# A four-level decoder on one core: Level 1's output weights streamed with their means removed, and one variance step moved

## The chip, the core and the metric

The kernel runs on one core of a Trainium2 chip. The metric is the time of the whole program on the device in microseconds (us), given as the median of several runs.

## What is computed

A batch of 32 sequences of 128 tokens with 128 features (`x`) goes through four levels. Every block is followed by a layer norm of the residual sum, here written for Level 0 and Level 1:

```python
x = _layernorm(x + _L0_ffn_ref(x, ...))
x = _layernorm(x + _L1_attn_ref(x, ...))
# _L1_attn_ref, DEPTH = 4 layers:
for i in range(DEPTH):
    x = x + self_attention(layer_norm(x, ln1_g[i], ln1_b[i]), Wq[i], Wk[i], Wv[i], Wo[i], bo[i])
    h = layer_norm(x, ln2_g[i], ln2_b[i])
    x = x + (jax.nn.gelu(h @ W1[i] + b1[i], approximate=False) @ W2[i] + b2[i])
```

A norm subtracts the mean over the 128 features, divides by the deviation, and some norms then apply a gain and a shift. If the stream that enters has mean zero over its features, and each matrix and bias that is added to it has had its own mean over the output features taken away, the sum has mean zero as well, and the subtraction has nothing to do. The three expert mixtures, Level 2 and Level 3 follow Level 1 and end in the same way.

## The kernel before

**Layout.** Features lie on the 128 partitions, tokens along the free axis. The batch is cut into `GROUPS` = 4 groups of 8 sequences, a group into two chains of 4 sequences (512 tokens, one PSUM bank). The chains are named c = 0 (the first) and c = 1 (the second). `sequence` writes the list of steps of each part of the model for each group (norms, attention `mha`, `mlp`, `route`, `combine` and so on). `segments` gathers the norms that stand ahead of a stage into one segment with it.

**Order.** Each engine (TensorE = PE, ScalarE = ACT, VectorE = DVE, GpSimd = POOL, SyncE = SP) has a program of its own, written by the same walk over the segments, and waits for the others on semaphores. Ahead of each stage stands a `front` for each chain: a Python generator that issues one step each time it is stepped. A stage's body steps the next segment's first chain (`then`) twice near its end, `crossing` interleaves what is left of both chains, and the stage after it steps the second chain (`second`). On PE a norm is two steps:

- `centre` (L735 to L748): a matmul with `center` takes the mean away and leaves the centred chain in PSUM. A norm with the mark `centred=True` returns at once: its input has mean zero already.
- `variance` (L752 to L763): waits for the squares from ACT (`square`, L1432), then a matmul with `average` spreads the mean square over the partitions. For a centred norm it first issues `waiting(c, i) + 1` filler matmuls that compute nothing wanted (`fill`, L734): 1 for the first chain, 4 for the second where the norm is the first of its segment.

ACT follows with `inverse_deviation` (Ln at L1441, Exp at L1444), DVE with `apply` (L1795 without gain; L1804 and L1810 with it). A float32 matmul of 512 columns stands in the trace as two instructions, a bf16 filler as one.

**The stages on both sides of the norms in question.** `mha` on PE (from L826): in its last turn (t = 9) it turns the last softmax sums (`turn_spread`, L916), steps the next front once, runs `attend` for the last sequence (fillers, then L942 and L949), steps the front a second time, and projects the second chain (`output`, L962). DVE's last turn is: finish that sequence (`context`, L2119 and L2120), add the second chain's residual (L2130), then `apply` of the first chain. ACT's last turn is: copy the turned sums (`take_spread`, L1590), then `square` and `inverse_deviation` of the first chain. `keyed_mha` is the same with the softmax kept by key; it is used by `L1_xattn`, `L2_a1`, `L2_a2` and `L3_ffn`. `mlp` on PE (L1207 up, L1225 down): two up-matmuls of the first chain, one step of `second`, the other two, four fillers, the second chain's up-matmuls once its norm is done, then the down-matmuls, with a step of `then` after the second and after the fourth of the second chain. ACT runs eight Gelus between two table loads; DVE adds the residuals (L2200).

**Norms of Level 1.** Each layer has `ln1` ahead of the attention and `ln2` ahead of the MLP; `L1_attn_ln` follows the fourth layer. Only `ln1` of layer 0 is marked centred. Level 1's weights do not stay in SBUF: SP streams them, with all other large weights, through four slots (`load_weights`, L2638), each four pieces ahead.

**Start of the program.** A setup block makes the constants and centres some small weights and biases (L589 to L599 on DVE, matmuls L622 on PE). Then SP loads the inputs, writes zeros to `expert_rows` in 36 transfers (L2686) and loads the inputs of groups 1 to 3, before the first streamed weights (L2649).

Of the kernel before, what the change touches and what calls it, by code (L numbers as in the profile page):

```python
# [20 lines left out]
P = 128  # L21
# [15 lines left out]
DEPTH = 4  # L37
# [9 lines left out]
PAIRS = 2 * TOKENS  # L47

# [44 lines left out]
def shared_pieces():  # L93

    out = {"L0_ffn_shared": [("L0_ffn_W1_s", 512), ("L0_ffn_W2_s", 512)]}
    for i in range(DEPTH):
        out[f"L1_{i}"] = [(f"L1_{i}_Wq", 64), (f"L1_{i}_Wk", 64), (f"L1_{i}_Wlin", 128), (f"L1_{i}_Wv", 128),
                          (f"L1_{i}_Wo", 128)]
        out[f"L1_{i}_mlp"] = [(f"L1_{i}_W1", 512), (f"L1_{i}_W2", 512)]
    for a in ("L2_a1", "L2_a2"):  # L100
        out[a + "_qk"] = [(f"{a}_w{k}", 512) for k in "qk"]
        out[a + "_vo"] = [(f"{a}_wv", 512), (f"{a}_li1", 512)]
        out[a + "_mlp"] = [(f"{a}_li{k}", 512) for k in (2, 3)]
    return out


def streamed():

    out, at = [], {}
    column = 0  # L110
    for name, entries in shared_pieces().items():
        at[name] = column
        column += columns(entries)[1]

    def piece(name, g, freed):
        entries = shared_pieces()[name]
        out.append(dict(name=tagged(name, g), group=g, entries=entries, column=at[name], width=columns(entries)[1],
                        freed=freed, block=None))

    def blocks_of(name, glu):  # L120
        width = columns(expert_entries(glu))[1]
        for b in range(BLOCKS):
            out.append(dict(name=f"{name}_b{b}", group=None, entries=[], column=0, width=width, block=(name, b),
                            freed=[("rows", (name, b))]))
# [37 lines left out]
def sequence(part, g):  # L162
# [36 lines left out]
    elif part == 1:  # L199
        e = combine("L0_combine", X)  # L200
        e = norm("L0_ffn_ln", "u", e, X)
        for i in range(DEPTH):
            n = f"L1_{i}"
            y = X if i == 0 else "y"
            e = norm(n + "_ln1", y, e, "hn", g=n + "_ln1", centred=i == 0)
            e = mha(n, "hn", e, y, "y", D=16, mask="causal", linear=True, bo=n + "_bo")
            e = norm(n + "_ln2", "y", e, "hn", g=n + "_ln2")
            last = i == DEPTH - 1
            e = mlp(n + "_mlp", "hn", e, "y", "u" if last else "y", [X] if last else [],
                    W1=n + "_W1", b1=n + "_b1", W2=n + "_W2", b2=n + "_b2")  # L210
        e = norm("L1_attn_ln", "u", e, X)
# [172 lines left out]
def decoder(nc, io, known):  # L384
# [15 lines left out]
    with ExitStack() as ctx:  # L400
# [39 lines left out]
        centred_biases = ["L2_attn_bo", "L3_attn_bo", "L0_xattn_bv", "L3_xattn_bv", "L3_ffn_bo"]  # L440
        wmean = sb("wmean", [P, len(centred_weights) + 1])
# [65 lines left out]
        back = [sb(f"back{c}", [P, 2, PER, P]) for c in C]  # L507
        btmp = back[0][:].rearrange("p i s d -> p (i s d)")[:, 0:2 * BLOCKS * EXPERTS] \
# [193 lines left out]
        with nc.Block() as block:  # L702

            @block.tensor
            def _(pe):
# [284 lines left out]
                def keyed_mha(st, second, then):  # L990
# [124 lines left out]
                    for t in range(GROUP + 2):  # L1115
                        if t == GROUP + 1:
# [31 lines left out]
                        if t == GROUP + 1:  # L1148
                            step(then)
# [232 lines left out]

                def front(seg, c):
# [4 lines left out]
                    for i, st in enumerate(seg["norms"]):  # L1388
                        centred_in, variance_in = norm_rings(seg, c, i)
                        centre(st, c, centred_in, i)  # L1390
# [384 lines left out]
            def _(dve):  # L1775
# [212 lines left out]
                def mha(st, second, then):  # L1988
# [146 lines left out]

                    for t in range(GROUP + 2):
                        if t < GROUP:
# [216 lines left out]
                def list_blocks(st):  # L2354
# [7 lines left out]
                    dve.wait_ge(*have("rank", (last, CHAINS - 1)))  # L2362
                    link(V.tensor_tensor(count, carry[:, ALL], W("expert_base"), ALU.subtract))
# [256 lines left out]
            def _(sp):  # L2620
# [16 lines left out]
                def load_weights(i, p):  # L2637
# [9 lines left out]
                    else:  # L2647
                        src = io["w_stream"][:, p["column"]:p["column"] + p["width"]]
                    sp.dma_start(slots[p["slot"]][:, 0:p["width"]], src  # L2649
                                 ).then_inc(*made(f"weights{p['slot']}", p["name"], 16))  # L2650

# [47 lines left out]
                for i, p in enumerate(stream):  # L2699
                    if p["block"] and p["block"][1] == 0:  # L2700
                        st = next(st for st in MIXTURES if st["name"] == p["block"][0])
                        sp.wait_ge(*have("listed", st["name"]))
                        last = tagged(st["route"], GROUPS - 1)
                    load_weights(i, p)
# [194 lines left out]
```

## Time and profile before

| | |
|---|---|
| median of 3 runs | 4874.08 us (4871.3 to 4888.53) |
| the profiled execution, its own time | 4887.87 us |
| its span (first to last instruction) | 4885.4 us |
| PE busy | 4340.8 us, 89% of the span |
| DVE busy | 2403.7 us, 49% |
| ACT busy | 2320.1 us, 47% |
| POOL busy | 533.6 us, 11% |
| mean granted TensorE clock | 0.961 of full speed |

The span is the time between the first and the last instruction of that execution; 2.5 us of its own time lie around it. Busy shares are averages over stages with different limits, and a busy PE includes the fillers.

### The profile page before, as it was taken

The page shows a single profiled execution, that of the slowest core. Times are in us where ns is not written, and L with a number is a line of the kernel's source. Part 1 is how long each engine was busy: PE and PEld are TensorE (multiplying, and loading weights), DVE is VectorE, ACT ScalarE, POOL GpSimd, SP SyncE. Part 2 cuts the span into 40 slices and gives each one's busy share as a digit, 9 for nine tenths or more (in the row PEclk, how much of TensorE's full clock was granted, in tenths as well). Part 3 has the DMA queues.
Part 4 walks back from the last instruction along what each step waited for, and adds up shares of the span by engine and source line. Part 5 has one row for each costly group of instructions (what it writes and reads, how often), then busy time and mean ns, then how long its engine had stood idle before and what let it go on. Part 6 is the DMA issues. An engine that isn't in the chain of part 4 may idle for free.

```text
span 4885.4 us, 95405 instructions
## 1 busy us (share of the span) xinstructions
PE 4340.8 (89%) x36517; PEld 2514.1 (51%) x36517; DVE 2403.7 (49%) x6528; ACT 2320.1 (47%) x7413; POOL 533.6 (11%) x623
## 2 busy tenths in 40 slices
PE   7888998989989998998899888998899888998896
PEld 4444774454454454456554454454554454544592
DVE  5555225536546546545453455536563455536423
ACT  4566433444444444442454446445554446445343
POOL 0111430001001001005210001100020001100150
PEclk9999999999999999999899999999999899999898
DMA  5000540000000000005300000000000000000172
GB/s 201 12 11 11 154 152 18 12 8 26 14 8 26 14 8 16 9 3 172 95 15 14 10 6 10 24 14 1 6 25 14 10 6 10 10 2 1 48 230 80
DMA packets 107774, 183.75 MB, mean 38 GB/s; under 512 B 13344, under 2 KB 69408, under 8 KB 107200
## 3 DMA queue, kind: packets, MB, share of 16 engines
q1 hardware_dynamic: 92544, 147.51, 9.8%
q0 software_dynamic: 13632, 28.04, 1.6%
q8 instruction: 299, 4.90, 0.4%
q10 hardware_dynamic: 1152, 2.10, 0.1%
q14 instruction: 147, 1.20, 0.1%
HBM read 126.36 MB, written 51.23 MB: 36 GB/s over the span
## 4 chain that ended last, share of the span: by engine, by line
PE 68%; DVE 15%; ACT 9%; issue 4%; DMA 2%; POOL 1%; SPq 0%; DVEq 0%; POOLq 0%; ACTq 0%
PE bank L727 6%; PE bank L886 6%; PE bank L760 4%; PE bank L1225 3%; PE bank L1325 3%; PE bank L903 3%; PE bank L1336 3%; PE bank L748 3%; PE bank L1207 3%; PE bank L807 3%; PE bank L1040 3%; PE bank L1024 3%; DVE rowmax L2030 3%; PE bank L734 3%; PE bank L872 2%
## 5 line engine op out<-in xcount | busy, mean ns | idle before, releaser
L1567 ACT ACTIVATE work<-bank,rowmax 128x128 f32<-128x128 f32 x2048 | 717.4, 390 | 203.8 <-DVE rowmax L2030 203.8
L727 PE MATMUL bank<-mask_causal,identb 128*128 128x512 bf16 x2103 | 572.0, 396 | 27.5 <-DVE qd L1872 8.7
L1567 ACT ACTIVATION_READ_ACCUMULATOR work<-bank,rowmax 128x1 f32 x2048 | 471.9, 230 | 0.0
L2030 DVE TENSOR_REDUCE rowmax<-bank 128x4 f32<-128x512 f32 (+1 forms) x640 | 348.6, 578 | 236.0 <-PE bank L886 232.7
L1910 DVE TENSOR_REDUCE rowmax<-bank 128x4 f32<-128x308 f32 (+1 forms) x512 | 275.4, 579 | 314.9 <-PE bank L1029 170.1
L903 PE MATMUL bank<-ident,work 128*128 128x128 f32 x2048 | 317.1, 284 | 88.3 <-DVE probsT L2096 79.5
L1501 ACT ACTIVATE probsT<-bank 77x512 f32<-77x512 f32 (+1 forms) x512 | 276.6, 591 | 241.2 <-PE bank L1059 241.2
L727 PEld LDWEIGHTS bank<-mask_causal,identb 128*128 128x128 bf16 x2103 | 201.1, 102 | 274.0 <-issue 99.9
L903 PEld LDWEIGHTS bank<-ident,work 128*128 128x128 f32 x2048 | 240.0, 144 | 186.6 <-DVE probsT L2096 123.9
L1441 ACT ACTIVATE part<-bank,eps 128x512 f32<-128x512 f32 x232 | 157.7, 680 | 370.9 <-PE bank L760 370.4
L886 PE MATMUL bank<-km,q 32*128 32x512 f32 (+1 forms) x1280 | 310.4, 561 | 0.0
L2096 DVE COPY probsT<-bank 128x512 f32<-128x512 f32 (+1 forms) x544 | 291.3, 556 | 32.2 <-PE bank L903 30.8
L760 PE MATMUL bank<-sq,average 128*128 128x512 f32 x464 | 260.2, 648 | 29.8 <-ACT sq L1432 28.9
L2586 POOL COPY spread<-small 128x2 f32<-128x2 f32 x48 | 9.4, 196 | 2462.7 <-ACT spreadT L1669 2416.8
L1432 ACT ACTIVATE sq<-bank 128x512 f32<-128x512 f32 (+1 forms) x160 | 94.0, 588 | 352.2 <-PE bank L748 352.2
L734 PE MATMUL bank<-mask_causal,identb 128*128 128x512 bf16 x772 | 222.4, 398 | 40.2 <-DVE hn L1810 16.5
L2607 POOL DMA_INDIRECT pair_rows<-qd,dest x234 | 223.9, 957 | 242.3 <-DVE qd L2449 197.1
L1325 PE MATMUL bank<-qd,slot 128*128 128x256 f32 x936 | 226.3, 386 | 0.8 <-issue 0.8
L1731 ACT ACTIVATE work<-bank,slot 128x256 f32<-128x256 f32 x312 | 138.1, 474 | 185.0 <-PE bank L1325 185.0
L942 PE MATMUL bank<-probsT,vm 128*32 128x128 f32 x4096 | 186.1, 278 | 44.6 <-ACT probsT L1579 18.5
L942 PEld LDWEIGHTS bank<-probsT,vm 128*32 128x32 f32 x4096 | 127.3, 110 | 132.6 <-issue 103.2
L1336 PEld LDWEIGHTS bank<-slot,work 128*128 128x128 f32 x1560 | 192.3, 192 | 6.0
(357 smaller groups left out, 7912.7 us busy)
## 6 DMA issues: line engine op xcount, KB each, us to landing
slot<-in_w_L_ffn SPq DMA_DIRECT2D x78, 578.0 KB
slot<-in_w_stream SPq DMA_DIRECT2D x41, 512.0 KB
expert_rows<-slot SPq DMA_DIRECT2D x36, 516.0 KB, 6.2
slot<-in_w_L_ffn SPq DMA_DIRECT2D x39, 450.0 KB
qd<-expert_rows SPq DMA_DIRECT2D x117, 129.0 KB
back<-pair_rows SPq DMA_DIRECT2D x24, 512.0 KB, 5.3
slot<-in_w_stream SPq DMA_DIRECT2D x16, 256.0 KB
pair_rows<-qd,dest POOLq DMA_INDIRECT x234
```

What stands on the lines that cost most here:

```text
L727: nc.tensor.matmul(b[:], identb[:], mask["causal"][:].unsqueeze(1).to_broadcast([P, 4, P]), start=True, stop=True)
L734: nc.tensor.matmul(b[:], identb[:], mask["causal"][:].unsqueeze(1).to_broadcast([P, 4, P]), start=True, stop=True)
L760: nc.tensor.matmul(b[0:rows, 0:w], average[0:rows, 0:rows], B["sq"][c][0:rows, 0:w], start=True, stop=True).then_inc(*made("variance", (n, ...
L886: nc.tensor.matmul(banks.where(("scores", n, c, s, r))[:, 0:J * nk], B["q"][c][g32, s * P:(s + 1) * P], km[c][g32, s, 0:J, 0:nk], start=no ...
L903: ins = nc.tensor.transpose(b[0:nk, j * P:(j + 1) * P], probs[t % 2][:, r, j, 0:nk], ident[:])
L942: ins = nc.tensor.matmul(b[g32, 0:P], vals[c][0:nk, s, j, g32], pr[0:nk, r, j, :], start=(j == 0), stop=(j == J - 1))
L1325: nc.tensor.matmul(b[:, 0:ROW_BLOCK], E(st, k, w)[:, m * P:(m + 1) * P], src, start=True, stop=True).then_inc(*made(label, (n, k, m)))
L1336: ins = nc.tensor.matmul(cols(b, s), hid[k % 2][:, m, s * P:(s + 1) * P], w[:, m * P:(m + 1) * P], start=(m == 0), stop=(m == M - 1))
L1501: nc.scalar.activation(probsT[t % 2][0:nk, r, :, :], banks.where(("keyed", n, c, s, r))[0:nk, :] .rearrange("p (j t) -> p j t", j=4), ACT. ...
L1567: ins = nc.scalar.activation(out, raw, ACT.Exp, bias=top, accum_out=expsum[t % 2][:, 4 * r + j:4 * r + j + 1])
L2030: V.tensor_reduce(m[:, 4 * r:4 * r + J], banks.where(("scores", n, c, s, r))[:, 0:J * nk] .rearrange("p (j k) -> p j k", j=J), AX_X, ALU.m ...
L2096: ins = V.tensor_copy(out, raw)
```

## The change

Level 1's matrices `Wo` and `W2` and its biases `bo` and `b2` have their means over the output features removed once. The eight biases join the list that the setup block centres. The matrices of a layer (640 columns) are loaded to a buffer (the two `back` tiles in turn), centred by DVE in the first two groups' `L0_attn`, and written to a new DRAM tensor `w_outs`; a streamed piece of Level 1 is then two transfers, its own columns and its centred ones. `ln1` of layers 1 to 3, `ln2` of all layers and `L1_attn_ln` are marked centred. In PE's `front`, a centred norm of the first chain now issues its `variance` in the first of its two steps, in the whole program, and nothing in the second. `keyed_mha` with D = 8 takes both of its steps at the place of the second.

```diff
@@ sequence, part 1
-            e = norm(n + "_ln1", y, e, "hn", g=n + "_ln1", centred=i == 0)
+            e = norm(n + "_ln1", y, e, "hn", g=n + "_ln1", centred=True)
             e = mha(n, "hn", e, y, "y", D=16, mask="causal", linear=True, bo=n + "_bo")
-            e = norm(n + "_ln2", "y", e, "hn", g=n + "_ln2")
+            e = norm(n + "_ln2", "y", e, "hn", g=n + "_ln2", centred=True)
...
-        e = norm("L1_attn_ln", "u", e, X)
+        e = norm("L1_attn_ln", "u", e, X, centred=True)
@@ decoder, setup
+        centred_biases += [f"L1_{i}_{b}" for i in range(DEPTH) for b in ("bo", "b2")]
...
+        outs = [t[:].rearrange("p i s d -> p (i s d)")[:, 0:OUT_COLS] for t in back]
@@ PE, keyed_mha
-                        if t == GROUP + 1:
+                        if t == GROUP + 1 and D == 32:
                             step(then)
...
                         if t == GROUP + 1:
+                            if D != 32:
+                                step(then)
                             step(then)
@@ PE, front
+                def at_once(seg, c):
+                    return c == 0
...
                         centred_in, variance_in = norm_rings(seg, c, i)
+                        if st["centred"] and at_once(seg, c):
+                            variance(st, c, variance_in, i)
+                            yield
+                            yield
+                            continue
                         centre(st, c, centred_in, i)
                         yield
                         variance(st, c, variance_in, i)
@@ DVE, mha
+                    def centre_outs(i):
+                        w = outs[i % 2].rearrange("p (m d) -> p m d", d=P)
+                        mean = lcol[0][:, 0:OUT_COLS // P]
+                        dve.wait_ge(*have(f"outs_loaded{i % 2}", i))
+                        link(V.tensor_reduce(mean, w, AX_X, ALU.add))
+                        link(V.tensor_scalar(mean, mean, 1.0 / P, None, ALU.mult))
+                        V.tensor_tensor(w, w, mean.unsqueeze(2).to_broadcast([P, OUT_COLS // P, P]), ALU.subtract
+                                        ).then_inc(*made("outs_centred", i))
                     for t in range(GROUP + 2):
+                        if n in (tagged("L0_attn", 0), tagged("L0_attn", 1)) and t in (4, 5):
+                            centre_outs(2 * st["group"] + t - 4)
@@ SP, load_weights
+                    if p["outs"]:
+                        own, at = p["width"] - p["outs"][0], p["outs"][1]
+                        sp.dma_start(slots[p["slot"]][:, 0:own], src[:, 0:own]
+                                     ).then_inc(*made(f"weights{p['slot']}", p["name"] + "_in", 16))
+                        sp.dma_start(slots[p["slot"]][:, own:p["width"]], io["w_outs"][:, at:at + p["outs"][0]]
+                                     ).then_inc(*made(f"weights{p['slot']}", p["name"], 16))
+                        return
@@ SP, after the inputs of groups 1 to 3
+                load_outs(0)
+                load_outs(1)
+                keep_outs(0)
+                keep_outs(1)
+                load_outs(2)
+                load_outs(3)
+                keep_outs(2)
+                keep_outs(3)
```

`load_outs(i)` loads layer i's `Wo` and `W2` into `outs[i % 2]` (two transfers); `keep_outs(i)` waits for `centre_outs(i)` and writes the 640 columns to `w_outs`. Left out of the cut: the sizes `OUT_COLS` and `OUTS`, the piece's field `outs`, and two waits on the last writes to `w_outs` (DVE ahead of `list_blocks` of the first mixture, SP ahead of the first piece of Level 1).

## Rows read from the trace of the kernel before

**Rows 1.** The page, the chain that ended last: shares by engine.

```profile
PE 68%; DVE 15%; ACT 9%; issue 4%; DMA 2%; POOL 1%; SPq 0%; DVEq 0%; POOLq 0%; ACTq 0%
```

**Rows 2.** Lines by form, PE: `centre`; busy us, mean ns of one.

```profile
L748 PE MATMUL bank<-y,center 128*128 128x512 f32 x160 | 87.6, 630 | 17.5 <-DVE y L1810 15.0 <-DVE y L2130 2.2
```

**Rows 3.** Timeline, PE, from Level 1's attention into the MLP (start us, us, operation).

```profile
847.02 0.81 PE L734 MATMUL bank<-mask_causal,identb 128*128 128x512 bf16 x3
...
848.58 1.13 PE L760 MATMUL bank<-sq,average 128*128 128x512 f32 x2
849.54 1.02 PE L962 MATMUL bank<-oL,slot 128*128 128x512 f32 x2
...
851.41 1.13 PE L748 MATMUL bank<-y,center 128*128 128x512 f32 x2 [0.20 <-DVE y L2130]
852.64 1.96 PE L1207 MATMUL bank<-hn,slot 128*128 128x512 f32 x4
854.43 1.02 PE L760 MATMUL bank<-sq,average 128*128 128x512 f32 x2
```

**Rows 4.** Timeline, ACT, the same stretch.

```profile
846.36 0.27 ACT L1590 ACTIVATE spreadT<-bank 64x128 f32<-64x128 f32 x1 [2.23 <-PE bank L916]
```

**Rows 5.** Timeline, DVE, the same stretch and the end of the MLP.

```profile
850.60 0.75 DVE L2130 SCALAR_TENSOR_TENSOR y<-bank,small,y 128x512 f32<-128x512 f32 x1 [1.39 <-PE bank L962]
851.27 0.74 DVE L1804 SCALAR_TENSOR_TENSOR hn<-bank,small,part 128x512 f32<-128x512 f32 x1
...
865.37 0.75 DVE L2200 SCALAR_TENSOR_TENSOR y<-bank,small,y 128x512 f32<-128x512 f32 x1 [7.23 <-PE bank L1225]
```

**Rows 6.** Timeline, PE, from the MLP's end into the next layer's attention.

```profile
866.89 1.02 PE L748 MATMUL bank<-y,center 128*128 128x512 f32 x2
...
869.46 1.02 PE L760 MATMUL bank<-sq,average 128*128 128x512 f32 x2
...
873.23 1.93 PE L807 MATMUL bank<-hn,slot 128*64 128x512 f32 x4 [0.16 <-DVE hn L1810]
875.09 1.12 PE L760 MATMUL bank<-sq,average 128*128 128x512 f32 x2
```

**Rows 7.** Windows: busy of PE, PEld, DVE, ACT, POOL, then PE clock, DMA.

```profile
2853.00:2856.00 3.00, 1.32 (x2) 0.40 (x2) 0.69 (x1) 1.73 (x6) 0.00 (x0) 0.80 0.00 0
3403.00:3406.00 3.00, 1.29 (x3) 0.53 (x4) 0.82 (x2) 1.76 (x6) 0.00 (x0) 1.00 0.00 0
```

**Rows 8.** Timeline, PE, four other places with centred norms.

```profile
992.86 0.82 PE L734 MATMUL bank<-mask_causal,identb 128*128 128x512 bf16 x3 [2.03 <-DVE hn L1810]
...
1098.98 1.10 PE L760 MATMUL bank<-sq,average 128*128 128x512 f32 x2 [0.78 <-ACT sq L1432]
...
1100.35 1.02 PE L760 MATMUL bank<-sq,average 128*128 128x512 f32 x2
...
3028.25 0.81 PE L734 MATMUL bank<-mask_causal,identb 128*128 128x512 bf16 x3
...
3033.81 1.13 PE L760 MATMUL bank<-sq,average 128*128 128x512 f32 x2 [0.64 <-ACT sq L1432]
...
3391.02 0.81 PE L734 MATMUL bank<-mask_causal,identb 128*128 128x512 bf16 x3
```

**Rows 9.** Timeline, ACT, the squares at the last two of these places.

```profile
3028.99 0.63 ACT L1432 ACTIVATE sq<-u 128x512 f32<-128x512 f32 x1
...
3391.76 0.63 ACT L1432 ACTIVATE sq<-u 128x512 f32<-128x512 f32 x1
```

**Rows 10.** Timeline, the setup block and the first `L0_attn`: PE, DVE, SP.

```profile
14.21 2.26 PE L622 MATMUL bank<-small,center 128*128 128x1 f32 x10 [2.80 <-DVE small L595]
...
73.86 1.29 DVE L2030 TENSOR_REDUCE rowmax<-bank 128x4 f32<-128x512 f32 x2 [1.56 <-PE bank L886]
...
73.67 0.43 SPq L2649 DMA_DIRECT2D slot<-in_w_stream  x1
```

**Rows 11.** Tile x, 60 to 90 us: its six loads behind the zeroing.

```profile
DMA to landing us min/median/max: 4.8/5.1/5.4
```

More of the change, by code:

```diff
@@ L47 @@
 PAIRS = 2 * TOKENS
+OUT_COLS = 128 + 512
+OUTS = {}
 def small_entries():
@@ L98, in shared_pieces @@
                           (f"L1_{i}_Wo", 128)]
+        OUTS[f"L1_{i}"] = (128, i * OUT_COLS)
         out[f"L1_{i}_mlp"] = [(f"L1_{i}_W1", 512), (f"L1_{i}_W2", 512)]
+        OUTS[f"L1_{i}_mlp"] = (512, i * OUT_COLS + 128)
     for a in ("L2_a1", "L2_a2"):
@@ L117, in piece @@
         out.append(dict(name=tagged(name, g), group=g, entries=entries, column=at[name], width=columns(entries)[1],
-                        freed=freed, block=None))
+                        freed=freed, block=None, outs=OUTS.get(name)))
     def blocks_of(name, glu):
@@ L122, in blocks_of @@
         for b in range(BLOCKS):
-            out.append(dict(name=f"{name}_b{b}", group=None, entries=[], column=0, width=width, block=(name, b),
+            out.append(dict(name=f"{name}_b{b}", group=None, entries=[], column=0, width=width, block=(name, b), outs=None,
                             freed=[("rows", (name, b))]))
@@ L2362, in list_blocks @@
                     dve.wait_ge(*have("rank", (last, CHAINS - 1)))
+                    if st["shared"]:
+                        dve.wait_ge(*have("outs_kept0", DEPTH - 2))
                     link(V.tensor_tensor(count, carry[:, ALL], W("expert_base"), ALU.subtract))
@@ L2648, in load_weights, with load_outs, keep_outs @@
                         src = io["w_stream"][:, p["column"]:p["column"] + p["width"]]
+                    if p["outs"]:
[5 more added lines that the diff above has]
+                        return
                     sp.dma_start(slots[p["slot"]][:, 0:p["width"]], src
                                  ).then_inc(*made(f"weights{p['slot']}", p["name"], 16))
+                def load_outs(i):
+                    if i >= 2:
+                        sp.wait_ge(*have(f"outs_kept{i % 2}", i - 2))
+                    for p in stream:
+                        if p["name"] in (tagged(f"L1_{i}", 0), tagged(f"L1_{i}_mlp", 0)):
+                            n, at = p["outs"][0], p["outs"][1] - i * OUT_COLS
+                            end = p["column"] + p["width"]
+                            sp.dma_start(outs[i % 2][:, at:at + n], io["w_stream"][:, end - n:end]
+                                         ).then_inc(*made(f"outs_loaded{i % 2}", i if at else ("o", i), 16))
+                def keep_outs(i):
+                    sp.wait_ge(*have("outs_centred", i))
+                    sp.dma_start(io["w_outs"][:, i * OUT_COLS:(i + 1) * OUT_COLS], outs[i % 2]
+                                 ).then_inc(*made(f"outs_kept{i % 2}", i, 16))
                 def load_rows(name, k):
@@ L2703, in _ @@
                         last = tagged(st["route"], GROUPS - 1)
+                    if p["name"] == tagged("L1_0", 0):
+                        for h in range(2):
+                            sp.wait_ge(*have(f"outs_kept{h}", DEPTH - 2 + h))
                     load_weights(i, p)
@@ L2889, in program @@
         io["expert_rows"] = nc.dram_tensor("expert_rows", (ROWS, ROW), F32, kind="Internal").ap()
+        io["w_outs"] = nc.dram_tensor("w_outs", (P, DEPTH * OUT_COLS), F32, kind="Internal").ap()
         io["kept"] = nc.dram_tensor("kept", (P, BATCH * P), F32, kind="Internal").ap()
```

## The prediction, made before the changed kernel ran

> **What bounds the kernel now.** I read the page first: the chain that ended last lies on PE for 68% and on no transfer to speak of [rows 1]. So the change has to be read on PE's path, at the seams between stages, where a chain of steps is waited for. Next the grouped lines: a centring matmul is two instructions of 592 to 630 ns each [rows 2] that follow each other after some 0.43 us, so 0.86 us of PE. Then the timeline of one layer of Level 1, at both of its norms, on all three engines [rows 3 to 6]. The reader should see that a layer repeats its times almost to the hundredth, and that at each seam PE is the engine whose order of work decides. Last I read the other places that the moved step touches [rows 8, 9], and the start [rows 10, 11].
>
> **The seam after the attention (`ln2`, 16 times).** Before: PE issues `centre` of chain 0, at 847.02 the fillers and `attend` of the last sequence, at 848.58 the variance of chain 0 (its squares were ready long before), at 849.54 the projection of chain 1 [rows 3]. DVE adds that residual at 850.60 and only then applies the norm of chain 0, at 851.27 [rows 5]. The change puts the variance of chain 0 ahead of `attend`. Its squares cannot start before ACT has copied the turned sums, 846.36 plus 0.27 us [rows 4], and they take 0.63 us [rows 9], so they end at about 847.2; centring is gone, yet PE stands until then. The variance holds PE for 0.86 us, so `attend` begins at 848.06, not 847.02: 1.04 us later. The finished sequence then reaches DVE 1.04 us later; the projection no longer has the variance in front of it and starts at about 850.3, not 849.54: **0.76 us later**. The residual of chain 1 follows, and behind it on DVE, in its order of work, `apply` of chain 0, which the up-matmuls wait for: they start at 853.4, not 852.64. The earlier variance buys nothing here, as DVE comes to `apply` after the residual anyway.
>
> Chain 1: its squares are now ready early (no centring, which began at 851.41 [rows 3]), but its variance still stands behind the first two up-matmuls, and four fillers now stand between (they were three, ahead of the centring, in a time when PE waited). So it begins at 853.4 + 1.79 + 0.86 = 856.05, not 854.43 [rows 3]: **1.62 us later**. Ln, Exp, `apply`, the table load and the Gelus hang on it in a row, and the second chain's up-matmuls too. So 16 x 1.62 = +25.9 us.
>
> A gain beside it: in two of the 16 layers PE waits 2.03 us here for a bank that holds chain 0's centred values (at 992.86 [rows 8]), about 1.7 us more than elsewhere. That bank is not taken any more: -3.4 us.
>
> PE is idle from the end of the projection (850.3 + 0.86) to 853.4, 2.2 us, where fillers and a centring stood. The clock: the same idle of 2.17 us was followed by a stretch at a mean of 0.80 (some of it at 1.2 GHz) at 2853 us and by full speed at 3403 us [rows 7]; after 2.03 us, at 992.86, it stayed at full speed. I take half. At 1.2 GHz the 3.5 us of matmuls from 853.4 to the end of the variance would be 3.5 us longer at most; I take half of that again, as the low stretch may begin late. So 16 x 1/2 x 1.75 = +14 us, with ends of 0 and 56.
>
> **The seam after the MLP (`ln1` of layers 1 to 3, 12 times; `L1_attn_ln`, 4 times).** The residual of chain 0 ends at 866.12 [rows 5], its squares now at 866.8, the centring at 866.89 [rows 6] is gone and the variance takes its place: it ends some 2.3 us earlier than now (it began at 869.46). But `apply` of chain 0 again stands on DVE behind chain 1's residual, whose last down-matmuls end at 866.89 + 0.22 + 0.86 + 1.72 + 0.15 = 869.84; `apply` begins 0.7 us after that [rows 5] and takes 1.3, so the q and k matmuls begin at about 871.95, not 873.23. Chain 1's variance comes after them and its four fillers: 871.95 + 1.75 + 0.86 = 874.56, not 875.09. Everything that the scores wait for hangs on that one: 12 x -0.5 = -6 us. At `L1_attn_ln` the residual is two operations of DVE, so the squares come later and the gain is eaten: 0, between -2 and +2.
>
> **The other places where the first step now holds the variance.** `L2_attn_ln` (4 times): `attend` started at 3028.25 [rows 8]; the squares of chain 0 end at 3029.62 [rows 9], so `attend` starts at 3030.5 and, with the variance out of its way, the projection 1.3 us later. Then a second norm follows in the same segment: its variance for chain 0 now stands ahead of the first norm's variance for chain 1, and waits for squares that come 0.6 us after those of chain 1; its own 0.86 and four fillers (0.86) pass before the variance that now begins at 3033.81 [rows 8]. Together 3.6 us; I take 3.4: +13.6 us. `L3_attn_ln` (4 times): `attend` started at 3391.02, and will at 3392.39 + 0.86: +2.2 us, all of it on the way to the projection; 4 x 2.1 = +8.5 us. `L1_0_ln1` in groups 1 to 3: two variances change places, 1100.35 - 1098.98 = 1.37 us [rows 8]: +4 us. At `xattn` and in `keyed_mha` with D = 8 the matmuls stay in their order: 0.
>
> **The start.** Eight more biases in the setup block: 10 instructions for five took 2.26 us [rows 10], so 3.6 us, and 0.6 for eight copies: +4.2 us, all in the open.
>
> In the first `L0_attn` DVE waits 1.56 us, till 73.86, for the scores of the fifth item [rows 10]. Now it waits there for a load that SP issues at about 73.7 (where now the first weights go out [rows 10]), behind six input loads that took 4.8 to 5.4 us to land [rows 11]: it lands at about 78.9. Centring 640 columns is a reduction and a subtraction at 0.69 us for 512 columns each, so 0.86 twice, and a small one: 1.95 us. The row maxima begin at 80.9: +7.0 us, and all of that stage waits behind DVE. The other three times the load is there, and 1.95 us stand in an idle of 1.56: +0.4 each. Together +8.2, from +5 (a landing in 2.7 us) to +12 (the clock falls in that wait). The Trainium skill's page DMA: Bandwidth & Descriptors, section Anatomy of one DMA, puts one transfer at about 2.0 us plus its bytes at 436 GB/s (stated for GpSimd's queue); an estimate by that page is 2.75 us for the 320 KB here, and the sum would be some 2 us less. The row was taken in the same queue with the zeroing ahead, so it is used.
>
> The split of each Level 1 piece adds 32 SP issues of 0.43 us [rows 10]; they are hidden, as a slot is filled four pieces ahead, 70 us before it is needed. Writing to `w_outs` and SP's waits for DVE hold back only the shared weights and later contexts, needed 100 us later. `apply` and `square` read SBUF instead of PSUM at the same times within 0.03 us.
>
> **The sum.** 25.9 - 3.4 + 14 - 6 + 13.6 + 8.5 + 4 + 4.2 + 8.2 = **+69 us**. The profiled execution took 4887.87 us, 13.8 above the median of 4874.08; I put the same difference on the median: 4943, and say 4942 us. A measurement of this kernel can tell 0.5% (24 us) from no change. The ends: without clock losses, and with 2.5 for 3.4 at Level 2, about +45; with every clock loss at its upper end, +115.
>
> **Rivals.**
> 1. *Faster, by the removed centring.* The mechanism: chain 1's variance at `ln2` is not held back. It decides where PE can issue that variance as soon as the squares are there, at 850.60 + 0.76 + 0.75 + 0.63 = 852.7 [rows 5, 9] instead of 854.43: 16 x -1.7 = -27; at `ln1` q and k would set the end, 16 x -1.28 = -20; with the start +12 that is -35, 4839 us. Against it: the program's order puts up-matmuls and fillers in front, and PE stood idle for 0.64 us at 3033.81 [rows 8] although fillers that wait for nothing came next. Chance 0.06.
> 2. *The moved step costs nothing.* The work behind the variance would be covered and only the start and the fillers stay: +12.4 + 16 x 0.86 - 6 - 3.4 = +17, 4891 us. For it: rows after a seam often show a second wait that could absorb a microsecond. Against it: DVE's and ACT's next steps are waiting on PE in each of them. Chance 0.13.
> 3. *The clock falls at every seam.* Idle of 2.2 us in all 16 layers, each at the full 3.5 us: 69 - 14 + 56 = +111, 4985 us. Rows 7 show that it can, and that it need not. Chance 0.12.
> 4. *The change does not get its weights in time.* If the second transfer of a piece came late, PE would wait some 5 us [rows 11] in each of 16 MLPs: +149 us, 5023 us. Against it: the slots are filled two layers ahead. Chance 0.03.
>
> **The numbers.** The forecast has 0.66. Slower by over 0.5% are the forecast, 3 and 4: 0.81; within it is 2: 0.13; faster is 1: 0.06. The range 4900 to 4990 holds the forecast's own range and rival 3.
>
> **What would show it.** Right: `centre` falls by 128 instructions; after Level 1's attention the residual of chain 1 comes 0.7 to 0.8 us later from ACT's copy of the sums, chain 1's variance 1.6; at `ln1` q and k come earlier; in the first `L0_attn` one wait of DVE for a transfer of some 6 us. Wrong: if a layer of Level 1 (70 us) is no longer than before, the order of DVE behind the residual is not what sets the end there; if Level 2 and 3 keep their times, the moved variance was covered.

## The result, and the profile after

The changed kernel took 4968.3 us (median of ten runs, 4963.27 to 4977.65), the kernel before 4877.53 beside it (ten runs, 4861.99 to 4900.03): a ratio of 1.0182, 95% interval 1.0163 to 1.0202. It is slower by 1.8%. The profiled execution took 4975.39 us (span 4973.4) where that of before took 4887.87 (4885.4): 87.5 us more. The mean granted clock fell from 0.961 to 0.954.

The centring is gone as the diff says: 112 matmul instructions fewer on tile `y`, 16 fewer on `u`, so 128. In their place stand 64 more fillers (L734 x772, now L740 x836) and 16 more matmuls in the setup block, so PE's busy time hardly falls: 4339.4 us after 4340.8. First the chain that ended last [rows 1], then PE's grouped lines of `centre` [rows 2; on `u` there were 112]. PE carries less of the end, "issue" a little more:

```profile
PE 66%; DVE 15%; ACT 9%; issue 5%; DMA 2%; SPq 1%; POOL 1%; DVEq 0%; POOLq 0%; ACTq 0%
```

```profile
L754 PE MATMUL bank<-u,center 128*128 128x512 f32 x96 | 66.0, 776 | 17.2 <-DVE u L2506 7.9 <-DVE u L2236 5.9 <-DVE u L1824 3.2
...
L754 PE MATMUL bank<-y,center 128*128 128x512 f32 x48 | 29.6, 702 | 20.4 <-DVE y L1827 20.2
```

The layer of rows 3 to 6 stands 23 us later now. PE, ACT and DVE from the attention into the MLP, one fence each (start us, us, operation; the idle time before it and what ended it stand in brackets):

```profile
870.31 1.13 PE L766 MATMUL bank<-sq,average 128*128 128x512 f32 x2 [0.66 <-ACT sq L1449]
871.27 0.81 PE L740 MATMUL bank<-mask_causal,identb 128*128 128x512 bf16 x3
...
873.61 1.10 PE L968 MATMUL bank<-oL,slot 128*128 128x512 f32 x2 [0.71 <-DVE oL L2137]
876.77 3.62 PE L1215 MATMUL bank<-hn,slot 128*128 128x512 f32 x4 [2.07 <-issue]
...
881.09 1.02 PE L766 MATMUL bank<-sq,average 128*128 128x512 f32 x2
```

```profile
869.47 0.27 ACT L1607 ACTIVATE spreadT<-bank 64x128 f32<-64x128 f32 x1 [2.26 <-PE bank L922]
...
875.52 0.63 ACT L1449 ACTIVATE sq<-y 128x512 f32<-128x512 f32 x1 [2.71 <-DVE y L2147]
882.15 0.69 ACT L1458 ACTIVATE part<-bank,eps 128x512 f32<-128x512 f32 x1 [6.00 <-PE bank L766]
```

```profile
874.74 0.75 DVE L2147 SCALAR_TENSOR_TENSOR y<-bank,small,y 128x512 f32<-128x512 f32 x1 [1.28 <-PE bank L968]
875.41 0.74 DVE L1821 SCALAR_TENSOR_TENSOR hn<-y,small,part 128x512 f32<-128x512 f32 x1
876.19 0.49 DVE L1827 TENSOR_SCALAR hn<-hn,small 128x512 f32<-128x512 f32 x1
...
892.03 0.75 DVE L2228 SCALAR_TENSOR_TENSOR y<-bank,small,y 128x512 f32<-128x512 f32 x1 [7.23 <-PE bank L1233]
896.54 0.75 DVE L2228 SCALAR_TENSOR_TENSOR y<-bank,small,y 128x512 f32<-128x512 f32 x1 [3.76 <-PE bank L1233]
```

The reader should see four things. From ACT's copy of the turned sums (869.47, before 846.36) to chain 1's residual it is now 5.27 us, before 4.24: 1.03 later. The four instructions of the up-matmuls take 3.62 us, where rows 3 have 1.96: PE runs at half speed. PE stands for 2.07 us ahead of them; the page calls it "issue", but the time at which it ends is that of `apply` on DVE (875.41 to 876.68). And chain 1's variance, whose squares ended at 876.15, begins at 881.09; ACT's Ln waits 6.00 us for it. From the copy of the sums to that variance it is 11.62 us, before 8.07.

The clock of these matmuls in this layer, and in the next one, where it held (windows; after the busy times of the five engines stands PE's clock):

```profile
876.70:879.70 3.00, 2.93 (x4) 1.32 (x5) 0.00 (x0) 0.00 (x0) 0.00 (x0) 0.50 0.06 18
949.75:952.75 3.00, 2.88 (x9) 1.45 (x10) 0.01 (x1) 0.00 (x0) 0.00 (x0) 1.00 0.07 20
```

At the other end of the layer (PE), what stood in rows 6 as 869.46, 873.23 and 875.09:

```profile
893.76 1.02 PE L766 MATMUL bank<-sq,average 128*128 128x512 f32 x2
...
898.53 1.93 PE L813 MATMUL bank<-hn,slot 128*64 128x512 f32 x4
...
901.27 1.02 PE L766 MATMUL bank<-sq,average 128*128 128x512 f32 x2
```

Counted from the first residual of the MLP (865.37 and 892.03), q and k begin 6.50 us later instead of 7.86, chain 1's variance 9.24 instead of 9.72.

The start: PE's 26 instructions for the biases instead of ten, DVE's wait, and what PE does behind it; then the tile `back` with the wait and its loads.

```profile
14.21 5.68 PE L628 MATMUL bank<-small,center 128*128 128x1 f32 x26 [2.80 <-DVE small L601]
...
89.03 1.97 PE L909 MATMUL bank<-ident,work 128*128 128x128 f32 x8 [7.16 <-DVE probsT L2113]
```

```profile
83.48 0.82 DVE L2157 TENSOR_REDUCE lcol<-back 128x5 f32<-128x640 f32 x1 [6.70 <-DMA back<-in_w_stream]
...
85.28 2.48 DVE L2047 TENSOR_REDUCE rowmax<-bank 128x4 f32<-128x512 f32 x4
```

```profile
  DMA back<-in_w_stream: 6.7, 1
...
DMA to landing us min/median/max: 1.7/3.7/5.5
```

The row maxima that began at 73.86 [rows 10] begin at 85.28. The eight transposes of 1.09 us further up take 1.97 us at 89.03, after 7.16 us in which PE had nothing: half speed again, and it lasts until about 102.

By place, from the starts of the 232 squares of ACT, which pair one to one between the two profiles (us of after over before; Level 1's layers are counted in each group from the first squares of the first `ln2` to those of `L1_attn_ln`):

| place | predicted | measured |
|---|---|---|
| to the first norm's squares | 4.2 + 7.0 | 16.0 |
| the later `L0_attn` | 1.2 | 3.1 |
| Level 1's 16 layers | 25.9 - 3.4 + 14 - 6 = 30.5 | 41.0 |
| `L1_0_ln1`, groups 1 to 3 | 4 | 4.0 |
| Level 2's attention norms | 13.6 | 16.1 |
| `L3_attn_ln`, and the stretch behind it | 8.5 | 9.5 + 7.3 |
| all other stretches | 0 | -9.5 |
| sum | 69 | 87.5 |

### The profile page after: what moved, and what is told of

The parts are those of the page before. It is cut to its first block, busy times and chain, and to the rows that moved or that the text cites. A ratio compares the mean times of both kernels' runs of the same rounds, so it can differ in the third digit from the quotient of the medians.

```text
span 4973.4 us, 95295 instructions
## 1 busy us (share of the span) xinstructions
PE 4339.4 (87%) x36469; PEld 2514.8 (51%) x36469; DVE 2411.2 (48%) x6548; ACT 2320.2 (47%) x7413; POOL 535.4 (11%) x623
## 4 chain that ended last, share of the span: by engine, by line
PE 66%; DVE 15%; ACT 9%; issue 5%; DMA 2%; SPq 1%; POOL 1%; DVEq 0%; POOLq 0%; ACTq 0%
PE bank L733 5%; PE bank L892 5%; PE bank L766 4%; PE bank L740 3%; PE bank L1215 3%; PE bank L1233 3%; PE bank L909 3%; PE bank L1333 3%; PE bank L1344 3%; PE bank L1046 3%; PE bank L813 3%; PE bank L1030 2%; DVE rowmax L2047 2%; PE bank L878 2%; PE bank L754 2%
## 5 line engine op out<-in xcount | busy, mean ns | idle before, releaser
L733 PE MATMUL bank<-mask_causal,identb 128*128 128x512 bf16 x2103 | 574.2, 397 | 29.8 <-DVE qd L1889 8.7
L740 PE MATMUL bank<-mask_causal,identb 128*128 128x512 bf16 x836 | 250.3, 409 | 32.1 <-DVE hn L1827 12.4
L1215 PE MATMUL bank<-hn,slot 128*128 128x512 f32 x384 | 198.5, 653 | 37.8 <-issue 27.0
```

The costliest lines, as they stand in the source:

```text
L733: nc.tensor.matmul(b[:], identb[:], mask["causal"][:].unsqueeze(1).to_broadcast([P, 4, P]), start=True, stop=True)
L740: nc.tensor.matmul(b[:], identb[:], mask["causal"][:].unsqueeze(1).to_broadcast([P, 4, P]), start=True, stop=True)
L1215: nc.tensor.matmul(b[:, 0:TOK], W(st["W1"])[:, m * P:(m + 1) * P], B[st["src"]][c][:], start=True, stop=True).then_inc(*made("hid_raw", (n ...
```

## The experiments

Eleven kernels, each timed in five rounds beside the kernel before on the same chip; as the chips differ (the kernel before had medians of 4872.0 to 4885.2 us on the three used here), ratios are compared. A "layer" is the period from one `ln2` to the next in group 1 of Level 1, read from the squares, in layers in which the clock did not fall: 69.4 us before. In the changed kernel all three periods of that group hold a fall and take 72.2 to 72.4; where it did not fall (group 0, where before has 70.2) it takes 71.4, 1.3 us more than before.

| run | ratio to before, 95% | layer, us |
|---|---|---|
| changed kernel | 1.0182, 1.0163 to 1.0202 | 72.4 with the fall |
| e1 variance in the second place | 1.0044, 1.0028 to 1.0060 | 69.6 |
| e2 moved step alone | 1.0077, 1.0059 to 1.0095 | 69.4 |
| e3 apply ahead of the residual | 1.0080, 1.0060 to 1.0099 | 68.6 |
| e4 early load | 1.0153, 1.0132 to 1.0174 | 72.4 with the fall |
| e5 seven fillers in the stop | 1.0164, 1.0142 to 1.0187 | 70.7 |
| e6 no fillers ahead of the variance | 1.0183, 1.0157 to 1.0210 | 69.8 |
| e7 both chains' variance first | 1.0107, 1.0086 to 1.0129 | 68.9 |
| e8 selective: three edits | 1.0001, 0.9982 to 1.0019 | 68.6 |
| e9 e8 without fillers at `ln2` | 0.9983, 0.9968 to 0.9998 | 67.8 |
| e10 e8 without fillers at both norms | 0.9959, 0.9944 to 0.9974 | 67.0 |
| e11 e5 and e6 together | 1.0107, 1.0091 to 1.0124 | 69.8 |

**e1, the moved variance undone.** The weights stay centred.

```diff
                 def at_once(seg, c):
-                    return c == 0
+                    return False
```

and in `keyed_mha` the two steps of `then` go back to where before has them.

> The centred weights stay; the variance of the first chain goes back into the second step everywhere. Theory A (the moved variance is a cost wherever attend waits for it: after Level 1's attention, at Level 2, Level 3 and L1_0_ln1): those places return to the times of before, which takes about 16 + 17 + 4 us out; after Level 1's attention residual(1) is on time again, but the second chain's variance still stands behind the up-matmuls and four fillers, so some 0.9 us a layer stay there, and the clock still falls, as PE still stands for 2.2 us. The start's 19 us stay. About 4877 + 19 + 16 x 0.9 + some 15 for the clock - 3.5 - 6 = 4917 us, between 4900 and 4930. Rival B (the loss comes from the removed centring matmuls alone, as PE's idle and clock loss are theirs, and the moved variance is covered): no faster than after, 4955 to 4975. Rival C (the removed centring is worth what it takes off PE once the variance is back in its place): below 4890.

1.0044, a little below the range of A in ratios (4900/4877 is 1.0047). Levels 2 and 3 return to before's times, but for the clock. The layer is better than I had expected: 0.2 us over before where the clock held, not the 0.4 that I had put down (0.9 at `ln2` less 0.5 at `ln1`). In ten of 16 layers the clock falls at the same place, as PE stops for 2.07 us there just as well:

```profile
870.86 2.67 PE L1213 MATMUL bank<-hn,slot 128*128 128x512 f32 x4 [2.07 <-issue]
...
875.02 1.20 PE L766 MATMUL bank<-sq,average 128*128 128x512 f32 x2
```

So the stop, and with it the loss of the clock, belongs to the removed centring; the moved variance adds 1.1 us a layer, and Levels 2 and 3.

**e2, the moved variance alone**, on the kernel before: `at_once` and the order in `keyed_mha` as in the change, weights as they come.

```diff
+                        if st["centred"] and at_once(seg, c):
+                            variance(st, c, variance_in, i)
+                            yield
+                            yield
+                            continue
```

> The kernel before with the moved variance alone: weights as they come, Level 1's centring matmuls in place, so it acts only at L1_0_ln1, L2_attn_ln, L2_ln1 and L3_attn_ln. Theory A: attend waits for the squares and stands behind the variance: +4.0 us a group at Level 2, +2.4 and some clock at Level 3, +1.3 at L1_0_ln1 in three groups: 16 + 10 to 17 + 4 = +30 to +37 us, 4907 to 4915. Rival (these differences of the two profiles were the clock falling elsewhere, and what is late is made up behind the seam): within 10 us of before.

1.0077, +38 us: A. Level 1's layers keep their 69.4 us; by squares every Level 2 norm costs 4.0 us and every `L3_attn_ln` 2.4, as in the changed kernel. e1's 0.44% and e2's 0.77% leave 0.61% (30 us) of the 1.82% for the moved variance at Level 1's own norms; by the three profiled spans it is 88.0 - 31.6 - 36.2 = 20 us, and by the squares of Level 1's 16 layers (41.0 us over before, in e1 15.1) 26 us.

**e3, DVE's order**: after Level 1's attention `apply` of chain 0 goes ahead of the residual of chain 1.

```diff
+                        if t == GROUP + 1 and st["linear"]:
+                            step(then)
+                            step(then)
                         for c in C:
                             if t == output_step(c):
                                 add_residual(c)
-                        if t == GROUP + 1:
+                        if t == GROUP + 1 and not st["linear"]:
                             step(then)
                             step(then)
```

> The changed kernel, but after Level 1's attention DVE applies the norm of chain 0 ahead of the residual of chain 1. Theory A (the early variance buys nothing only because apply stands behind the residual on DVE, and PE's stop of 2.1 us there is what lowers the clock): the up-matmuls start at the end of the projection, 1.5 to 2 us sooner, at full speed (1.7 us less in 12 of 16 layers), the residual of chain 1 0.2 us later; the second chain's variance comes about 3 us sooner. 16 x 1.8 + 12 x 1.7 = 49 us less than after: about 4920, between 4905 and 4935. Rival B (what sets the end is the second chain's residual and squares, or the Gelus of the first chain, not the up-matmuls' start): 15 us less at most, 4953 or more. Rival C (the residual, now later, holds chain 1 back by apply's 1.3 us): slower than after by 5 to 20 us.

1.0080, 1.0% less than the changed kernel: A, and about its 49 us. PE:

```profile
860.66 1.10 PE L968 MATMUL bank<-oL,slot 128*128 128x512 f32 x2 [0.71 <-DVE oL L2137]
861.80 1.96 PE L1215 MATMUL bank<-hn,slot 128*128 128x512 f32 x4
...
864.45 1.02 PE L766 MATMUL bank<-sq,average 128*128 128x512 f32 x2
...
932.08 1.95 PE L1215 MATMUL bank<-hn,slot 128*128 128x512 f32 x4 [0.94 <-DVE y L2147]
```

```profile
860.44 0.73 DVE L1821 SCALAR_TENSOR_TENSOR hn<-y,small,part 128x512 f32<-128x512 f32 x1
...
861.80 0.75 DVE L2147 SCALAR_TENSOR_TENSOR y<-bank,small,y 128x512 f32<-128x512 f32 x1
```

The projection still waits for the attention's output, but the norm of chain 0 is now done when it ends. In 13 of 16 layers the up-matmuls follow it at once, at full speed, and a layer is 0.7 us shorter than before the change. In the other three PE stands for 0.94 us, until DVE has added chain 1's residual, which now comes later (932.08); the one fall of the clock is in one of these. The step on which my term for this seam rests, that `apply` stands behind the residual and makes the earlier variance worthless, is shown by this. Whether the same order would have helped the kernel before was not run. Its rows leave 0.2 us for it: there chain 0's Exp ends at 851.09, when the residual of chain 1 (850.60) is under way, and `apply` begins at 851.27 [rows 5].

```profile
850.46 0.63 ACT L1444 ACTIVATE part<-part 128x512 f32<-128x512 f32 x1
```

**e4, the first loads to be centred issued ahead of the zeroing.**

```diff
                 load_context(0)
+                load_outs(0)
+                load_outs(1)
                 for i in range(ZEROING):
...
-                load_outs(0)
-                load_outs(1)
                 keep_outs(0)
```

> The changed kernel, with the first four loads of the weights to be centred issued ahead of the zeroing, right behind the first inputs. Theory A (DVE's wait of 6.7 us in the first L0_attn is a transfer issued 6 us before it is needed, and PE's stop of 7.2 us in it lowers the clock): the wait goes, the two centrings of 1.9 us stand in idle times of 1.5, and the start loses only the setup's 3.7 us and about 1: 16.0 - 4.7 = 11 us less than after, 4957. Rival B (the centring's own work of 2 x 1.9 us on DVE is the cost, wherever the load lands): 7.7 us less or under. Rival C (the zeroing and the inputs behind it come later and hold the first stage): no gain, or slower.

1.0153; the interval overlaps that of the changed kernel, the profile is plain. DVE does not wait any more, the row maxima follow the third centring operation at once, 3.3 us later than before at 73.86, and to the first norm's squares it is 3.1 us more, not 16.0:

```profile
75.40 0.81 DVE L2157 TENSOR_REDUCE lcol<-back 128x5 f32<-128x640 f32 x1
...
76.45 0.82 DVE L2159 TENSOR_TENSOR back<-back,lcol 128x640 f32<-128x640 f32 x1
77.20 2.67 DVE L2047 TENSOR_REDUCE rowmax<-bank 128x4 f32<-128x512 f32 x4
```

A, then, with nothing left over for the centring itself: what stays is the setup.

**e5, seven fillers behind the projection of chain 1**, in the stop.

```diff
                         ins.then_inc(*made("proj", (n, c)))
+                        if c and st["linear"]:
+                            warm(7)
```

> The changed kernel with seven filler matmuls behind the projection of Level 1's second chain, where PE now stands for 2.07 us. Nothing else moves: the up-matmuls still wait for DVE's apply. Theory A (that stop is what lowers the clock, in 12 of 16 layers in the profile of after, at 1.7 us and in three of them 2.8): the four up-matmuls take 1.96 us instead of 3.62 in every layer, 16 layers give back some 24 us, 4944 against about 4968 of after. Rival B (the clock falls for another reason, as the lower activity of the whole seam): under 8 us less. Rival C (the fillers end after the norm is ready and hold the up-matmuls): no gain, or slower.

```profile
861.86 1.67 PE L733 MATMUL bank<-mask_causal,identb 128*128 128x512 bf16 x7
864.09 1.95 PE L1217 MATMUL bank<-hn,slot 128*128 128x512 f32 x4 [0.56 <-issue]
```

In the profile the clock falls in one of 16 layers instead of 12 (there the fillers themselves begin after 0.85 us of idle), Level 1's 16 layers take 19.6 us over before instead of 41.0, and each layer without a fall is 1.3 us longer than before, as in the changed kernel: A at its place. In the medians the gain is 0.18% (9 us) with both intervals some 0.2% to each side, so all of the 24 us is not confirmed there; the profiled execution itself was the fastest of its five (4940.59; the others 4954 to 4961).

**e6, without the four fillers** ahead of chain 1's variance.

```diff
-                        fill(b, waiting(c, i) + 1)
+                        fill(b, 0 if c and untagged(n)[0][:3] == "L1_" and untagged(n)[0][4:] == "_ln2" else
+                             waiting(c, i) + 1)
```

> The changed kernel without the four fillers ahead of the second chain's variance after Level 1's attention. Theory A (the 1.62 us of the prediction are 0.76 from the late attend and 0.86 from the fillers): that variance comes 0.86 us sooner, 16 x 0.86 = 14 us less, 4954. Rival B (the fillers stand in time that PE has anyway, or keep the clock up behind them): 0 to 5 us less, or slower.

By the median there is no gain (1.0183), but with 0.2 to 0.3% to each side of both ratios 14 us (0.3%) cannot be told from none. The profile shows the term: Level 1's 16 layers take 27.3 us over before, where those of the changed kernel take 41.0, so 13.7 us less. A layer takes 69.8 us without a fall and 71.5 with it in group 1, against 70.7 (e5) and 72.2 to 72.4 (the changed kernel). The clock falls in 13 of 16 layers, and now reaches the variance too, which takes 1.91 us instead of 1.02:

```profile
861.74 3.75 PE L1216 MATMUL bank<-hn,slot 128*128 128x512 f32 x4 [2.07 <-issue]
865.28 1.91 PE L767 MATMUL bank<-sq,average 128*128 128x512 f32 x2
```

**e11, e5 and e6 together.**

> The changed kernel with the seven fillers in PE's stop after Level 1's attention, and without the four ahead of the second chain's variance. Taking the four away alone left the time as it was (ratio to before 1.0183, after 1.0182): in its profile 13 of 16 layers fell to the lower clock, in that of after 12. Theory A (the four fillers cost 0.86 us a layer and are paid back by the clock alone): with the stop filled, the clock stays up and taking them away gives the full 16 x 0.86 = 14 us on top of what the seven give: 0.3% under the 1.0164 of the seven alone, 1.0135. Rival B (they stand in time that PE has anyway): the same as the seven alone, 1.0164.

1.0107: A, and more than its 1.0135. With the stop filled the clock falls in none of the 16 layers, and taking the four away gives 0.85 us a layer (70.67 to 69.82), some 14 us; the whole gained 0.57% (28 us), so about half of that is not this step. The four fillers cost what I had put down for them. That they pay it back by the clock as long as PE stops ahead of them is not shown: in e6's profile taking them away gives as much.

**e7, chain 1's variance at once too**, after Level 1's attention.

```diff
-                    return c == 0
+                    return c == 0 or bool(seg["prev"]) and seg["prev"]["kind"] == "mha" and bool(seg["prev"]["linear"])
```

> The changed kernel, but after Level 1's attention the second chain's variance too goes into the first step's place, ahead of the up-matmuls. Theory A (the second chain's variance, held behind the up-matmuls and four fillers, sets when Ln, Exp, the table load and the Gelus come): its squares end at about 0.7 us after the residual's end, the fillers stand in PE's stop, so the variance ends some 5 us sooner (877 instead of 882 in the layer read), the up-matmuls start 0.3 us later and at full speed: 4 to 5 us a layer, 64 to 80 us less than after, 4888 to 4904. Rival B (the up-matmuls' start is what sets the end, not that variance): within 10 us of after, 4958 to 4978. Rival C (the table load and the Gelus wait for something else, the clock alone is saved): about 4944.

```profile
861.57 1.12 PE L766 MATMUL bank<-sq,average 128*128 128x512 f32 x2 [0.64 <-ACT sq L1449]
862.53 3.60 PE L1215 MATMUL bank<-hn,slot 128*128 128x512 f32 x8
...
866.83 3.60 PE L1215 MATMUL bank<-hn,slot 128*128 128x512 f32 x8
```

1.0107, 0.75% (36 us) less than the changed kernel: between A and C. The variance now begins 6.74 us after the copy of the sums instead of 11.62, and the clock falls in no layer: a layer takes 0.5 us less than before. That is 3.5 us less than with the fall, not 4 to 5, because PE's eight up-matmul instructions of each chain now follow each other around four fillers, and the last Gelus wait for them (three waits of 0.17 us on ACT).

**e8, e9, e10: the change with its costs taken out.** e8 holds e3's order, e4's loads, and `at_once` only for Level 1's newly centred norms, with before's order in `keyed_mha`:

```diff
+                    n = untagged(st["name"])[0]
+                    return c == 0 and n[:3] == "L1_" and n not in ("L1_0_ln1", "L1_xattn_ln")
```

e9 adds e6's edit; e10 adds the same for `_ln1`.

> The changed kernel with three edits: the first loads to be centred go ahead of the zeroing, DVE applies chain 0's norm ahead of chain 1's residual after Level 1's attention, and the variance is moved only at Level 1's norms whose weights are newly centred (not at L1_0_ln1, Level 2, Level 3 and the cross-attentions, which go back to the order of before). Theory A (the costs are those places and that order, and they add up): after's 4968 less 49 for DVE's order, 10 to 14 for the start, 16 + 10 + 4 and some clock for the places: 4870 to 4880, no slower than before and perhaps 0.2% faster. Rival B (the second chain's variance still costs at Level 1): 4890 to 4910.

> The kernel with the three edits (early load, DVE's apply first, variance moved only at Level 1's newly centred norms), and without the four fillers ahead of the second chain's variance after Level 1's attention. Theory A (that variance sets when Ln, Exp, the table load and the Gelus come, and with the stop gone from PE the clock doesn't need the fillers): 0.86 us a layer, 14 us less than without this edit, a ratio of 0.997 to before. Rival B (without the fillers the clock falls there again, as it did in 13 of 16 layers with the order of after): 1.000 or more.

> As the run before it, with the fillers ahead of the second chain's variance gone at Level 1's norm after the MLP too. Theory A (the second chain's Ln, Exp and apply hang on it there as well): up to 0.86 us more in each of 16 layers, a ratio of 0.994 to before. Rival B (there the first chain's q, k and v set the scores' start, or PE stands longer and the clock falls): no better than the run before it.

e8 is equal to before (1.0001): the costs add up, and Levels 2 and 3 are back. e9 is at 0.9983 (0.9968 to 0.9998): its layer is 0.85 us shorter, and the interval holds the 0.997 expected and ends just below rival B's 1.000. e10 is at 0.9959, faster than before by 0.3 to 0.6%, and falls short of the 0.994 expected, though both seams give theirs (67.8 to 67.0). PE in e10, both seams:

```profile
852.68 1.10 PE L969 MATMUL bank<-oL,slot 128*128 128x512 f32 x2 [0.71 <-DVE oL L2137]
853.82 1.96 PE L1214 MATMUL bank<-hn,slot 128*128 128x512 f32 x4
855.61 1.02 PE L767 MATMUL bank<-sq,average 128*128 128x512 f32 x2
...
873.05 1.93 PE L814 MATMUL bank<-hn,slot 128*64 128x512 f32 x4
874.91 1.13 PE L767 MATMUL bank<-sq,average 128*128 128x512 f32 x2
```

In this layer there is no stop between projection, up-matmuls and variance. In three of the 16 layers of e8, e9 and e10 PE stands for 0.93 to 0.94 us ahead of the up-matmuls, as in e3, and the clock falls behind this in two, three and one of them. So taking the means out of the weights pays here, as soon as DVE's order, the fillers and the place of each variance fit it: by 2.4 us in a layer of 69.4, 0.8 of them in e8 already and 0.8 for each set of four fillers taken away (they stand only ahead of the variance of a centred norm). Sixteen layers would make 38 us of this, and the medians show 20; the start takes 3.3 of the difference, and the rest stays open.

## Why the prediction came out as it did

The sign held, and so did the mechanism of each seam; what the clock costs did not. The time is 26 us above the 4942 us forecast, inside the range, and lies between the forecast and rival 3. By the medians measured side by side the change costs 91 us, where the sum had 69.

- **The seam after the attention.** The 1.62 us were 1.9 in layers without a fall: the residual of chain 1 was 1.03 to 1.04 us late, not 0.76. I had taken the projection to start as soon as PE had no variance in front of it; it waits 0.71 us for DVE's part of the finished sequence (873.61), so nearly the whole delay of `attend` goes through. That DVE's order undoes the early variance is shown by e3, the 0.86 us of the fillers by the layers of e6 and e11. The two bank waits are gone: by squares 1.74 us at each of the two places, 1.7 predicted.
- **The clock, the step that failed.** I took half of the layers at half of the cost, +14 us. It fell in 12 of 16, and a fall put chain 1's variance off by 1.2 to 1.7 us, in three layers by 2.6: some 22 us. Rows 7 had one fall and one hold after 2.17 us, and from these two I took a half; the four kernels that hold the stop of 2.07 us in every layer (the changed one, e1, e4 and e6) lose the clock in 47 of 64. Rival 3, every layer at 3.5 us, had too many and too much. e3, e5 and e7, which take the stop away in three ways, hold the clock in 15, 15 and 16 of 16 layers. A shorter stop is not safe: behind the 0.93 to 0.94 us of e3, e8, e9 and e10 it falls in 7 of 12 layers, and in none of the 52 others of these kernels. The Trainium skill (TensorE: Matmul & The Clock Gate, section "HAM oscillation — how this bites in real kernels") describes a kernel in which the wait for a DMA ahead of every slice of work brings the slower clock back each time; here a stop of 2.07 us for another engine did so in 12 layers of 16, so the trace agrees in kind, but not for every stop.
- **The seam after the MLP.** -0.5 us in the layer read (9.24 against 9.72) and -0.6 by the periods (1.3 us less 1.9), predicted -0.5; q and k come earlier, chain 1's variance sets the rest.
- **The start.** The setup took 4.5 us (DVE's first q at 37.93, before 33.45; predicted 4.2), and the wait with its centring 7.0 more, as predicted. The wait ended 6.1 us after SP began to issue the loads, against 5.2 by the row that I took. By the Trainium skill (DMA: Bandwidth & Descriptors, section "Anatomy of one DMA — SWDGE (gpsimd) path"), whose fit is for GpSimd's queue, the estimate was 2.75 us; on SP's queue this trace shows the longer wait. What I left to the range's end is the clock: PE stood for 7.16 us and ran at half speed until 102, 4.6 us more. e4 shows that with the wait this goes too.
- **Levels 2 and 3.** 4.0 us a group against 3.4, and 2.4 against 2.1; e2 shows both without the rest of the change. The 7.3 us behind `L3_attn_ln` are the clock in the stretch behind it, from which rows 7 come; the prediction put this at nothing. It belongs to the moved variance in part: in the eight kernels that move it, the mean granted clock of this stretch is under 1.00 in all four groups (0.71 to 0.93, 32 of 32), in the five that don't (before, e1, e8, e9, e10) in ten of 20. Single groups say little: e1 loses the same 3.8 us in group 1, and e8 3.9 in group 3. Of the -9.5 of the other stretches 7.0 are not the change's: in one stretch of group 2 before ran at a lower clock (0.72, then 0.84) and after at 1.00. That these 7.0 make up for the unforeseen 7.3 is luck.
- **The rivals.** That the removed centring makes it faster is wrong for this change and right for e10. That the moved step is covered is refuted by e2. The weights were in time: nothing in Level 1 waits for a transfer into a slot.

## What to carry to other kernels

Work taken off the bounding engine shortens the path only if what it shared the wait with moves too: look at which instruction the other engine has in front of the one you have made ready earlier. An idle stretch of some 2 us on PE that a change leaves behind has a second price, paid by the matmuls behind it (here in 47 of 64 layers); forecast it for most places, not for half, expect it for a stop of 0.9 us too, and fill it or reorder before judging the change. Where a term of 14 us lies within the scatter of the medians, read it from the layers of the trace. A transfer that is needed for the first time early in the program is issued ahead of bulk work on the same queue.

## What was not expected of the hardware

A stop of 0.94 us can be followed by the lower clock: it came behind 7 of 12 such stops, and stayed away behind 17 of 64 stops of 2.07 us. And the lower clock can hold through dense work: in e7's profile, in the first group's cross-attention, it stays at 0.50 for 43 us in which PE is never idle; the same stretch of the changed kernel runs at 1.00 (windows, columns as above). It cost 16 us in that one execution; what kept it down there stays open.

```profile
1042.00:1085.00 43.00, 43.00 (x561) 32.41 (x559) 10.97 (x33) 13.46 (x33) 0.00 (x0) 0.50 0.01 2
```

```profile
1054.00:1097.00 43.00, 40.47 (x842) 30.29 (x842) 18.43 (x54) 21.68 (x54) 0.00 (x0) 1.00 0.01 3
```
